# Latent attention with zero-padded keys in place of 32-row tiles, and one buffer per head in the mixer

**Profile.** One profiled execution on the slowest core, in us unless ns is written; L12 is line 12 of the kernel. 1 busy time (PEld: TensorE's weight loads), 2 busy tenths in 40 slices (PEclk: granted clock), 3 DMA queues, 4 the chain that ended last, 5 costly groups with the idle time before them and its releaser, 6 DMA issues.

```text
span 251.5 us, 4769 instructions; the slowest of 8 cores (249.0 to 251.5 us)
## 1 busy us (share of the span) xinstructions
PE 225.8 (90%) x1713; PEld 149.4 (59%) x1713; DVE 172.5 (69%) x518; ACT 161.8 (64%) x312; POOL 52.2 (21%) x104
## 2 busy tenths in 40 slices
PE   6899799988899999999889799988999798799973
PEld 2477599973445589999854444552235695354562
DVE  4559966997991878887886971377713535891796
ACT  3679898953678877579736477283376744668630
POOL 7000223550473023547700100001000000010000
PEclk9999999999999999999999999995579999999999
DMA  4999819950034003993000000100000000000000
GB/s 114 248 387 293 280 31 250 319 200 1 0 96 156 3 0 100 268 231 96 0 3 0 0 3 0 27 16 0 3 0 4 0 0 3 0 0 4 0 3 21
DMA packets 6575, 19.87 MB, mean 79 GB/s; under 512 B 1044, under 2 KB 3220, under 8 KB 6040
## 3 DMA queue, kind: packets, MB, share of 16 engines
q1 hardware_dynamic: 6552, 19.57, 26.5%
HBM read 18.91 MB, written 0.13 MB: 76 GB/s over the span
## 4 chain that ended last, share of the span: by engine, by line
PE 55%; DVE 27%; ACT 9%; issue 5%; DMA 2%; SPq 1%; DVEq 0%; ACTq 0%
PE ps L568 12%; DVE small L1388 9%; PE ps L1231 7%; PE ps L825 7%; PE ps L612 6%; PE ps L1217 5%; PE ps L108 4%; PE ps L1190 4%; DVE x L906 3%; DMA consts<-in_consts 2%; ACT w_hi L170 2%; DVE xn L86 2%; PE ps L1160 2%; DVE P L894 2%; PE ps L1241 1%
## 5 line engine op out<-in xcount | busy, mean ns | idle before, releaser
L1388 DVE TENSOR_REDUCE small<-ps 128x2 f32<-128x512 f32 x64 | 41.5, 688 | 5.3 <-PE ps L1190 5.1
L108 PE MATMUL ps<-zeros 128*128 128x512 f16 x148 | 40.3, 402 | 3.0 <-POOL zeros L1793 1.8
L1348 ACT ACTIVATE P<-ps 128x1024 f32<-128x1024 f32 x28 | 28.3, 1024 | 21.2 <-PE ps L1217 21.0
L825 PE MATMUL ps<-w_down,P 128*128 128x128 f32 x244 | 32.6, 278 | 4.3 <-DVE x L906 2.5
L568 PE MATMUL ps<-x_hi,w_hi 128*128 128x256 f16 x129 | 35.2, 273 | 0.5 <-issue 0.4
L906 DVE SCALAR_TENSOR_TENSOR x<-ps,G,x 128x128 f32<-128x128 f32 x96 | 29.2, 346 | 9.0 <-PE ps L825 7.9
L568 PE MATMUL ps<-x_lo,w_hi 128*128 128x256 f16 x129 | 35.2, 273 | 0.0
L568 PE MATMUL ps<-x_hi,w_lo 128*128 128x256 f16 x129 | 35.2, 272 | 0.0
L825 PEld LDWEIGHTS ps<-w_down,P 128*128 128x128 f32 x244 | 29.5, 192 | 6.3 <-issue 5.8
L181 POOL TENSOR_TENSOR w_lo<-ring,w_hi 128x256 f16<-128x256 f32 (+2 forms) x22 | 27.3, 1260 | 28.0 <-ACT ring L172 26.7
L108 PEld LDWEIGHTS ps<-zeros 128*128 128x128 f16 x148 | 14.6, 105 | 17.1 <-issue 2.8
(11 more groups left out here) (286 smaller groups left out, 382.3 us busy)
## 6 DMA issues: line engine op xcount, KB each, us to landing
ring<-in_l1f_up SPq DMA_DIRECT2D x9, 512.0 KB, 4.7
w_down<-in_l1f_dn SPq DMA_DIRECT2D x1, 2304.0 KB, 18.7
ring<-in_l0f_up SPq DMA_DIRECT2D x4, 512.0 KB, 10.5
w_down<-in_l0f_dn SPq DMA_DIRECT2D x1, 2048.0 KB, 20.9
l0f_aux<-in_l0f_aux SPq DMA_DIRECT2D x1, 1108.0 KB, 14.7
w_down<-in_l2f_dn SPq DMA_DIRECT2D x1, 1024.0 KB, 9.4
ring<-in_l2f_up SPq DMA_DIRECT2D x2, 512.0 KB, 8.3
w_l2m<-in_l2m SPq DMA_DIRECT2D x1, 724.5 KB, 9.6
```

Of the source, the lines that this page charges most:

```text
L108: nc.tensor.matmul(k.ps[:, bank, :], k.shift_zeros[:, 0:P], k.shift_zeros[:, :], start=True, stop=True)
L825: ins = nc.tensor.matmul(y[:, n * N + t * P:n * N + (t + 1) * P], h[:, i * N + t * P:i * N + (t + 1) * P], k.dn[self.tag][:, blk * P:(blk ...
L1348: nc.scalar.activation(k.P32[:, u % 4, :], s, ACT.Exp, scale=self.scale).then_inc(self.s_ex, 1)
L1388: nc.vector.tensor_reduce(self.mx[:, g % 2, :, j], k.ps[:, j % 2, :].rearrange("p (t n) -> p t n", t=T), X_AXIS, ALU.max).then_inc(self.s_ ...
```

**Old kernel.**

- time, median of 3 runs: 253.33 us (253.16 to 254.29)
- profiled execution: its time, and its span on the slowest core (core 2): 253.48 us, 251.5 us
- mean granted TensorE clock, core 2: 0.965
- busy share of the span: PE, DVE, ACT, POOL: 90%, 69%, 64%, 21%
- chain that ended last: PE, DVE, ACT, issue, DMA: 55%, 27%, 9%, 5%, 2%
- the latent attention: first `Qaug` to start of its `attn`: 170.8 to 190.6 us
- its last `Qaug` starts at: 185.7 us
- attention 1 (full rows): first `Qaug`, last `Qaug`, start of `attn`: 142.0, 150.9, 156.0 us
- attention 3 (full rows): first `Qaug`, last `Qaug`, start of `attn`: 219.4, 228.3, 233.5 us
- KZ<-K transfers of 16 KB, x32: median from issue to landing: 1.8 us
- first `log_decay` product of the four heads starts at: 13.9, 14.6, 15.3, 15.9 us

**Task.**

```python
# mixer, per head (dh = 32)
log_d = where(tri(s), (cs - cs.T)[1:, 1:] + ig.T, neg)     # cs: cumulative log_sigmoid(fg)
m = max(log_d, -1)
c = q @ (k.T / sqrt(dh)) * exp(log_d - m)
h = c / (maximum(sum(c, -1), exp(-m)) + eps) @ v
# latent attention (L2_ffn), H = 16, KPH = 4
Q = (hs @ q_w + q_b).reshape(B, S, H, HD).transpose(0, 2, 1, 3)
K = (hs @ k_w + k_b).reshape(B, S, H, KPH).transpose(0, 2, 1, 3)
V = (hs @ v_w + v_b).reshape(B, S, H, KPH).transpose(0, 2, 1, 3)
scores = einsum('bhsk,bhtk->bhst', Q[..., :KPH], K) / sqrt(KPH)
ao = einsum('bhst,bhtv->bhsv', softmax(scores), V)         # then o_w, router, 8 gelu experts
```

**Change tried.** In the mixer every head gets its own buffer, in which the product overwrites the decay. The waits for a free buffer go; one weight conversion (`make_hi(1)`) moves behind the four exponentials, one (`make_hi(3)`) into the next stage; the columns of exp(-m) use another PSUM bank and are copied behind the last head's product. In the latent attention the keys go to the padded layout KZ: group 0 by four copies of DVE, groups 1 to 3 by four transfers each, issued by SP once DVE has packed the group. The products use all 128 rows, the three pairs of warm-up products go, and the transfers of attention 3's keys start after attention 2 instead of after attention 1.

```diff
--- before.py
+++ after.py
@@ -44,7 +44,6 @@
 WARM_CHOICE = (5, 4, 6)
 WARM_MIX = (4, 3, 3)
 WARM_UP = 8
-WARM_OWN = 2
 PIECE = 1024
 RING = 4
 
@@ -222,7 +221,8 @@
             self.whole(nc, sp, name, k.dn[name[:3]], d[name])
         for p in range(self.first["l2f"], len(self.pieces)):
             self.piece(nc, sp, p)
-        sp.wait_ge(attentions[1].done, 1)
+        attentions[2].place_own(nc, sp)
+        sp.wait_ge(attentions[2].done, 1)
         attentions[3].place_keys(nc, sp)
 
 
@@ -242,8 +242,7 @@
     rows = k.PH_f32[:, N:2 * N]
     wg = k.gate_w.rearrange("p (c n) -> p c n", c=3)
     wide = k.P32[:, 0, :]
-    dT = [k.P32[:, i, 0:W3] for i in range(2)]
-    cT = [k.P32[:, i, 512:512 + W3] for i in range(2)]
+    dT = [k.P32[:, i, at:at + W3] for at in (0, 512) for i in range(2)]
     Vm = k.P32[:, 2, 0:T * NH * (HD + 1)].rearrange("p (t h e) -> p t h e", t=T, h=NH)
     sq = k.P32[:, 3, 0:N].rearrange("p (t e) -> p t e", t=T)
     rms = k.P32[:, 3, N:N + D]
@@ -258,7 +257,7 @@
                                     "norm", "squares", "square_sums", "rstd")]
     L = k.loads
     lg_bank = lambda r: k.ps[:, 4 + r, :]
-    cols_psum = k.ps[:, 0, 400:400 + 4 * NH]
+    cols_psum = [k.ps[:, b, 400:400 + 2 * NH] for b in (0, 3)]
     out = k.ps[:, 4, 0:T * NH * (HD + 1)].rearrange("p (t h e) -> p t h e", t=T, h=NH)
 
     def tensor(pe):
@@ -294,15 +293,14 @@
 
         def weigh(r):
             pe.wait_ge(s_c, r + 1)
-            c = cT[r % 2]
+            c = dT[r]
             nc.tensor.matmul(out[:, 0, r, :], c[:, 0:P], Vm[:, 0, r, :], start=True, stop=True)
             nc.tensor.matmul(out[:, 1, r, :], c[:, P:N], Vm[:, 0, r, :], start=True, stop=False)
             nc.tensor.matmul(out[:, 1, r, :], c[:, N:W3], Vm[:, 1, r, :], start=False, stop=True).then_inc(s_o, 1)
 
         def turn(i, src):
             for t in range(T):
-                at = NH * (2 * i + t)
-                ins = nc.tensor.transpose(cols_psum[:, at:at + NH], src[:, t * P:(t + 1) * P], k.ident[0:NH, 0:NH])
+                ins = nc.tensor.transpose(cols_psum[i][:, NH * t:NH * (t + 1)], src[:, t * P:(t + 1) * P], k.ident[0:NH, 0:NH])
             ins.then_inc(s_tp, 1)
 
         for r in range(NH):
@@ -352,23 +350,20 @@
         L.make_hi(nc, act, 0, scale=False)
         act.wait_ge(s_top, 1)
         nc.scalar.activation(em, m_, ACT.Exp, scale=-1.0).then_inc(s_em, 1)
-        L.make_hi(nc, act, 1, scale=False)
         act.wait_ge(s_cols, 1)
         for r in range(NH):
             act.wait_ge(s_lg, r + 1)
-            if r >= 2:
-                act.wait_ge(s_c, r - 1)
             lg = lg_bank(r)
-            nc.scalar.activation(dT[r % 2][:, 0:N], lg[:, 0:N], ACT.Exp, bias=aT[:, 0, r:r + 1])
-            nc.scalar.activation(dT[r % 2][:, N:W3], lg[:, N:W3], ACT.Exp, bias=aT[:, 1, r:r + 1]).then_inc(s_d, 1)
+            nc.scalar.activation(dT[r][:, 0:N], lg[:, 0:N], ACT.Exp, bias=aT[:, 0, r:r + 1])
+            nc.scalar.activation(dT[r][:, N:W3], lg[:, N:W3], ACT.Exp, bias=aT[:, 1, r:r + 1]).then_inc(s_d, 1)
+        L.make_hi(nc, act, 1, scale=False)
         nc.scalar.preload_act_table_set("sqrt_and_others")
-        L.make_hi(nc, act, 2, scale=False)
         act.wait_ge(s_n, 1)
         nc.scalar.activation(squares, out[:, :, :, 0:HD], ACT.Square).then_inc(s_sq, 1)
-        L.make_hi(nc, act, 3, 0, 2, scale=False)
+        L.make_hi(nc, act, 2, 0, 2, scale=False)
         act.wait_ge(s_ss, 1)
         nc.scalar.activation(ss, ss, ACT.Sqrt).then_inc(s_rs, 1)
-        L.make_hi(nc, act, 3, 1, 2, scale=False)
+        L.make_hi(nc, act, 2, 1, 2, scale=False)
         act.wait_ge(L.s["consts"], 16)
         for p in prep:
             p.scalar(act)
@@ -405,16 +400,15 @@
         nc.vector.tensor_scalar(ntop, top, -1.0, None, ALU.mult).then_inc(s_ntop, 1)
         half = 2 * NH
         dve.wait_ge(s_tp, 1)
-        nc.vector.tensor_copy(k.small[:, 0:half], cols_psum[:, 0:half]).then_inc(s_cols, 1)
+        nc.vector.tensor_copy(k.small[:, 0:half], cols_psum[0]).then_inc(s_cols, 1)
         L.scale_lo(nc, dve, 0)
-        dve.wait_ge(s_tp, 2)
-        nc.vector.tensor_copy(k.small[:, half:2 * half], cols_psum[:, half:2 * half])
         for r in range(NH):
+            if r == NH - 1:
+                dve.wait_ge(s_tp, 2)
             dve.wait_ge(s_st, r + 1)
             dve.wait_ge(s_d, r + 1)
-            if r >= 2:
-                dve.wait_ge(s_o, r - 1)
-            nc.vector.scalar_tensor_tensor(cT[r % 2], k.ps[:, r, 0:W3], SCALE, dT[r % 2], ALU.mult, ALU.mult).then_inc(s_c, 1)
+            nc.vector.scalar_tensor_tensor(dT[r], k.ps[:, r, 0:W3], SCALE, dT[r], ALU.mult, ALU.mult).then_inc(s_c, 1)
+        st.link(dve, nc.vector.tensor_copy(k.small[:, half:2 * half], cols_psum[1]))
         L.scale_lo(nc, dve, 1)
         dve.wait_ge(s_o, NH)
         summed = out[:, :, :, 0:HD]
@@ -641,6 +635,7 @@
         for p in prep:
             p.scalar(act)
         f.turned_scalar(act)
+        L.make_hi(nc, act, 3, scale=False)
         f.exp_scalar(act)
         for e in range(E):
             if e >= R:
@@ -1117,6 +1112,8 @@
             self.s_place = self.key_sems[3]
         if self.own:
             self.s_v, self.s_vc = [k.sem(f"{tag}_values{x}") for x in ("", "_copied")]
+            self.s_own = k.sem(f"{tag}_first_keys_placed")
+            self.s_places = [None] + [k.sem(f"{tag}_keys_placed{g}") for g in range(1, GROUPS)]
         if self.mqa:
             self.select_sems()
         self.OT = [k.ps[:, 6 + g % 2, 0:N] for g in range(GROUPS)]
@@ -1139,11 +1136,16 @@
             for j in range(HG):
                 sp.dma_start(k.KZ[self.head(j), g, j, :], self.K[self.head(j), g, :]).then_inc(self.s_place, 16)
 
-    def rows(self, j):
-        return self.head(j) if self.own else slice(0, P)
-
     def head_keys(self, g, j):
-        return self.K[self.head(j), g, :] if self.own else self.k.KZ[:, 0 if self.mqa else g, j, :]
+        return self.k.KZ[:, 0 if self.mqa else g, j, :]
+
+    def place_own(self, nc, sp):
+
+        k = self.k
+        for g in range(1, GROUPS):
+            sp.wait_ge(self.s_prep, self.b_prep + g + 1)
+            for j in range(HG):
+                sp.dma_start(k.KZ[self.head(j), g, j, :], self.K[self.head(j), g, :]).then_inc(self.s_places[g], 16)
 
     def q_psum(self, g):
         return self.k.ps[:, (7, 5, 4, 7)[g], 0:N]
@@ -1184,10 +1186,14 @@
         if self.keys == "ctx" and g == 0 and js[0] == 0:
             pe.wait_ge(self.s_place, self.PLACED)
         for j in js:
+            if self.own and g == 0 and j == 2:
+                pe.wait_ge(self.s_own, 1)
+            if self.own and g and j == 0:
+                pe.wait_ge(self.s_places[g], 16 * HG)
             if 4 * g + j >= 2:
                 pe.wait_ge(self.s_rd, self.b_rd + 4 * g + j - 1)
             for t in range(T):
-                ins = nc.tensor.matmul(k.ps[:, j % 2, t * N:(t + 1) * N], k.Qs[self.rows(j), g, t * P:(t + 1) * P],
+                ins = nc.tensor.matmul(k.ps[:, j % 2, t * N:(t + 1) * N], k.Qs[:, g, t * P:(t + 1) * P],
                                        self.head_keys(g, j), start=True, stop=True)
             ins.then_inc(self.s_mx, 1)
 
@@ -1215,7 +1221,7 @@
         for t in range(T):
             for j in (2 * hc, 2 * hc + 1):
                 ins = nc.tensor.matmul(k.ps[:, 2 + j, t * N:(t + 1) * N], self.head_keys(g, j)[:, t * P:(t + 1) * P],
-                                       k.Qaug[self.rows(j), g % 2, :], start=True, stop=True)
+                                       k.Qaug[:, g % 2, :], start=True, stop=True)
         ins.then_inc(self.s_st, 1)
 
     def weigh(self, pe, g, parts=range(T)):
@@ -1274,10 +1280,6 @@
                 self.turn_out(pe, 0)
             if g + 1 < GROUPS:
                 self.max_scores(pe, g + 1, (2, 3))
-            if self.own and g + 1 < GROUPS:
-                if g:
-                    pe.wait_ge(self.s_ex, self.b_ex + 2 * g - 1)
-                warm_up(nc, k, WARM_OWN, 2)
             self.scores_T(pe, 2 * g)
             if 0 < g < GROUPS - 1:
                 self.weigh(pe, g - 1, (0,))
@@ -1374,6 +1376,13 @@
         if self.own:
             ins = nc.vector.scalar_tensor_tensor(self.K[:, g, :], self.k_psum(g), self.bias[:, 4 + g:5 + g],
                                                  k.hi[:, 4 + g % 2, :], ALU.add, ALU.add)
+        if self.own and g == 0:
+            k.dve_steps.link(dve, ins)
+            for j in range(HG):
+                ins = nc.vector.tensor_copy(k.KZ[self.head(j), g, j, :], self.K[self.head(j), g, :])
+                if j % 2:
+                    ins.then_inc((self.s_prep, self.s_own)[j // 2], 1)
+            return
         if self.mqa and g == 0:
             for j in range(2, HG):
                 ins = nc.vector.tensor_copy(k.KZ[self.head(j), 0, j, :], self.chosen_keys[self.head(j), :])
```

**Forecast.** It took DVE's conversion and ACT's table load to bound the mixer's end, and late keys to stop TensorE in the latent attention: 253.3 - 1.0 + 1.2 = 253.5 us, shaded to 253.3, range 251.0 to 255.5.

**After the run.** Change in run time: +2.1%.

The changed kernel takes 258.66 us (258.21 to 259.08) against 253.65 us (253.16 to 254.29), four runs each: ratio 1.0213, 95% interval 1.0185 to 1.0242. It is 5.0 us slower. The profiled execution took 258.34 us; its slowest core is core 3, with a span of 256.1 us.

What follows compares the result with a forecast made beforehand.

Steps and rivals of the forecast that it cites:

- the keys come late and stop TensorE in front of groups 1 and 3: Latent attention: group 1's first maxima 2.2 us late, group 3's keys near 181.6 us, TensorE idle about 3 us each time.
- the padded products could win it back: Latent attention at clock 0.50 from 169 to 186 us; up to 5 us lie in the clock and the warm-ups.
- The term for the latent attention: Late keys move attn to 191.1 us, +0.5 us; with half of 1.4 us for a low clock, +1.2 us.
- the clock's price: Tail of the latent attention: 1.4 us more if the clock is low behind the second gap; half of it taken.
- The price of a transfer: Key transfers of the latent attention: each lands 1.8 us after its issue; four issues take 2.49 us.
- The mixer: Exponentials end near 17.5 us instead of 19.1, stage end about 1.3 us earlier, some 0.3 given back: net -1.0 us.
- The conversion moved into the next stage: Stage after the mixer: the moved weight conversion gives some 0.3 us of the mixer's gain back.
- The strongest way to the slower side: Latent attention: the clock falls in both gaps and stays low past 186 us, 255.5 us in all.

**Why the prediction was wrong.**

It said 253.3 us, no change, within 251.0 to 255.5; the kernel takes 258.66 us, 2.1% more than before.

The main cause of the slowdown: the padded keys of the latent attention are placed by small transfers that nothing hides. TensorE takes its products in program order and stops twice, 3.1 and 3.35 us on the slowest core, until behind DVE's pack three issues of 0.51 to 0.76 us have passed and a fourth transfer has landed, 1.78 us after its own issue. Its clock falls to 0.50 in or just behind either stop. From the first packed keys to the normalised output the stage takes 29.7 us instead of 25.7 us on the slowest core (23.65 in the median core before). With the transfers and their waits left out (the products reading older keys) it takes 23.05 us; with the stops filled with products of zeros, the keys as late as before, it takes 26.8 us at full clock. So of about 6.7 us, at least 3.8 are wait and at most 2.9 are clock. Not all of the clock's part is the stops' doing: without the transfers the clock still fell once, for 3.4 to 6.8 us, beginning 5.5 to 6.7 us behind the first packed keys (4.1 to 5.9 us in the old kernel). The second fall comes only in kernels that wait for the transfers. Letting the first two heads of a group go two transfers earlier gave back 2.5 us of the stage and 3.15 us of the time, 262.75 instead of 265.9 us on the same chip.

Point by point:

- That the keys come late and stop TensorE in front of groups 1 and 3: right. The prediction had group 1 readable 7.1 us behind the first packed keys and its first maxima at 7.5; they were at 7.3 and 8.0 (DVE's copies had delayed that pack by 0.6 us, not by 0.3).
- That the old kernel ran this stage at half clock and that the padded products could win it back: right in direction. Half clock went from 17.1 to 10.2 us on the slowest core. It bought little, since the time went into the stops.
- The term for the latent attention, +1.2 us, is the step that failed. It was +0.5 us of waiting and half of 1.4 us for a low clock behind the second stop; it measured +4.0 us on the slowest core, and 5.2 to 6.9 us on the six cores that had taken 23.6 to 23.8 us before. The mechanism was there, its size was not. The prediction charged the clock only for the tail behind the second stop, 1.4 us, and took half of it. In fact the clock also fell in or just behind the first stop, which slowed the products between the stops, so that DVE waited for them, the fourth pack ended 1.4 us later than forecast (14.4 instead of 13.0 us behind the first packed keys), and its keys and the second stop with it. Within the same execution the fourth pack began 13.1 to 13.5 us behind the first packed keys on the cores whose first fall lasted 3.4 us, and at 13.9 to 14.0 us where it lasted 6.8 us; with the stops filled it began at 12.3 to 13.1 us. Behind the second stop the last Qaug took 6.2 us instead of 4.4. Those two, 1.4 + 1.8 us, are near the 2.9 us that the filled stops gave back. DVE's waits between the stops stand in the lines shown below this list.
- Taking half of the clock's price was the worse choice: the second fall came on all eight cores. The old trace had the clock falling after 0.9 us of idleness, beside which a stop of 3 us could hardly be a coin toss. The Trainium skill, "TensorE: Matmul & The Clock Gate", section "HAM oscillation — how this bites in real kernels", describes a case like this: TensorE waits for a DMA, the clock is throttled in the wait, and the next products start cold, each time again. The trace agrees for the first stop; behind the second the first 1.1 us of products still ran at 1.00 on the slowest core, and then the clock fell.
- The price of a transfer was right, 1.78 us from issue to landing. The Trainium skill's page "DMA: Bandwidth & Descriptors", section "Anatomy of one DMA — SWDGE (gpsimd) path", puts about 2.0 us of fixed cost on a DMA issued by GpSimd, most of it the receipt of the write; these were issued by SyncE and carried 16 KB, and the measured 1.78 us stand.
- The mixer, forecast at -1.0 us, gave about -0.2. The exponentials did end 1.6 us sooner behind the first log decay (3.6 instead of 5.2 us). But the stage's end was no longer bound by the conversions: DVE's conversion was done at 20.6 us and DVE then waited 0.83 us for TensorE's weighted sums, which the forecast had left out. From the first `log_decay` product to the mixer's end the changed kernel takes 9.0 us instead of 9.5. The conversion moved into the next stage stands in front of the first gelu and takes 0.3 of that back (17.2 to 17.3 us to the first down product, instead of 17.5, on cores at full clock there), as forecast. With the mixer's half alone the latent attention is untouched: 23.6 us in the median core.
- The strongest way to the slower side, a clock that falls in both stops, was named, but at 255.5 us. That lay 3.2 us short: it had no term for the second stop being pushed out by the first.

DVE's timeline in the changed kernel, core 3, between the two stops: two maxima waited for TensorE, whose clock was 0.50.

```profile
176.93 0.69 DVE L1397 TENSOR_REDUCE small<-ps 128x2 f32<-128x512 f32 x1 [0.59 <-PE ps L1196]
...
178.20 0.69 DVE L1397 TENSOR_REDUCE small<-ps 128x2 f32<-128x512 f32 x1 [0.57 <-PE ps L1196]
```

The timeline of DVE in the changed kernel's mixer shows the new bound, TensorE's line L299 (the weighted sums):

```profile
19.38 1.23 DVE L189 SCALAR_TENSOR_TENSOR w_lo<-ring,w_hi 128x1024 f16<-128x1024 f32 x1 [0.29 <-ACT w_hi L169]
21.44 0.17 DVE L417 TENSOR_TENSOR small<-ps,small 128x8 f32<-128x8 f32 x1 [0.83 <-PE ps L299]
```

Open: 0.9 us of the profiled difference lies ahead of the first `log_decay` product, where the cores of one execution differ as much; and whether the three removed pairs of warm-up products would have held the clock in the first fall was not tried. The old kernel had them, but its clock fell at 169.0 us on core 2, ahead of the first pair at 172.25 us.

**What to carry to other kernels.**

A small transfer in the middle of a dependent chain costs its issues in a row plus its landing, here 3.7 us for 64 KB in four pieces, and an in-order TensorE queue passes that on to everything behind it. Price a stop on TensorE twice, once as the wait and once as the clock afterwards, and follow the second price through to the next producer; a mean clock that rises says nothing about the time. Instead of one wait for four pieces, let the first consumer wait only for the pieces that it reads.

**What the runs showed of the hardware.**

- The clock fell with no idle piece on TensorE longer than 0.8 us, when it was busy 0.86 of 2 us in short pieces (the kernel without the transfers). With 12 and 13 products of zeros in the stops it stayed at 1.00 on all eight cores.
- With padded 128-row products and no wait for transfers the stage took 23.05 us, 3.4 to 6.8 us of it at half clock; with the 32-row tiles it had taken 23.65 us, with 10.2 or 17.1 us at half clock.
- The chips of the later runs granted 0.81 for 19 to 55 us, mostly in the expert stages, a level that the traces of the first chip do not show; the kernel before went from 253.65 us on the first chip to 259.25 and 261.75 us there.
